# Storing x0 of tiles 1 to 3 in 2 KB runs, with the transposes of tiles 2 and 3 at earlier units

## The diff under test

For tiles 1 to 3 the layout in `x0t` changes. Partition 64 u + 2 f + h now holds field f for the four places d = 8 h + 4 u + 0..3, 512 numbers that stand next to each other in `x0_dram`. Before, partition 16 f + d of column block q held 128 numbers of one place. PE makes the new layout with eight matmuls against the identity, each with every eighth column of `emb` as its weights, in place of four transposes. The store of such a tile is four DMAs with runs of 2 KB, 264 in all, where it was three with runs of 512 B, 1,056 in all. Tile 0 keeps its form. Tile 2 is transposed ahead of unit 1 of layer 2 of pair 2, tile 3 ahead of unit 3 of layer 2 of pair 4; both stood at unit 5.

```diff
-TRANSPOSE_AT, DENSE_AT, MLP3_AT = 5, 4, 1
+TRANSPOSE_AT, DENSE_AT, MLP3_AT = {2: 1, 3: 3}, 4, 1
...
-        STORES = 3
+        FIRST_STORES, STORES = 3, 4
...
-            sp.wait_ge(x0_stored, 16 * STORES)
+            sp.wait_ge(x0_stored, 16 * FIRST_STORES)
...
                 if p % 2 == 0:
-                    sp.wait_ge(x0_stored, 16 * STORES * (p // 2 + 1))
+                    sp.wait_ge(x0_stored, 16 * (FIRST_STORES + STORES * (p // 2)))
...
             def store_x0(tile):
                 act.wait_ge(x0t_ready, tile + 1)
-                base = tile * X0ROWS * ROW
+                base, rest = tile * X0ROWS * ROW, X0ROWS - 2 * FIELDS
+                if tile == 0:
+                    for row in (0, FIELDS):
+                        act.dma_start(bass.AP(x0_dram, base + row * ROW, [[P, P], [8 * ROW, 4], [1, P]]), x0t[:, :, :]).then_inc(x0_stored, 16)
+                    act.dma_start(bass.AP(x0_dram, base + 2 * FIELDS * ROW, [[P, rest * DIM], [1, P]]), x0t[0:rest * DIM, 0, :]).then_inc(x0_stored, 16)
+                    return
                 for row in (0, FIELDS):
-                    act.dma_start(bass.AP(x0_dram, base + row * ROW, [[P, P], [8 * ROW, 4], [1, P]]), x0t[:, :, :]).then_inc(x0_stored, 16)
-                rest = X0ROWS - 2 * FIELDS
-                act.dma_start(bass.AP(x0_dram, base + 2 * FIELDS * ROW, [[P, rest * DIM], [1, P]]), x0t[0:rest * DIM, 0, :]).then_inc(x0_stored, 16)
+                    act.dma_start(bass.AP(x0_dram, base + row * ROW, [[CH, 2], [PC, 2 * FIELDS], [1, CH]]),
+                                  x0t.rearrange("p q b -> p (q b)")).then_inc(x0_stored, 16)
+                for up in range(2):
+                    act.dma_start(bass.AP(x0_dram, base + 2 * FIELDS * ROW + up * CH, [[PC, 2 * rest], [1, CH]]),
+                                  x0t[HID * up:HID * up + 2 * rest, :, :].rearrange("p q b -> p (q b)")).then_inc(x0_stored, 16)
...
                 pe.wait_ge(x0t_ready, tile)
+                if tile > 0:
+
+                    for n in range(DIM // 2):
+                        d = 4 * (n % 2) + n // 2
+                        op = pe.matmul(t_ps[HID * (d // 4):HID * (d // 4 + 1), d % 4, :], emb[:, tile % 2, d:FIELDS * DIM:DIM // 2], ident[:, :],
+                                       start=True, stop=True)
+                    op.then_inc(x0_transposed, 1)
+                    return
```

More of the change, by code:

```diff
@@ L541, in store_x0 @@
                 act.wait_ge(x0t_ready, tile + 1)
-                base = tile * X0ROWS * ROW
-                for row in (0, FIELDS):
-                    act.dma_start(bass.AP(x0_dram, base + row * ROW, [[P, P], [8 * ROW, 4], [1, P]]), x0t[:, :, :]).then_inc(x0_stored, 16)
-                rest = X0ROWS - 2 * FIELDS
-                act.dma_start(bass.AP(x0_dram, base + 2 * FIELDS * ROW, [[P, rest * DIM], [1, P]]), x0t[0:rest * DIM, 0, :]).then_inc(x0_stored, 16)
+                base, rest = tile * X0ROWS * ROW, X0ROWS - 2 * FIELDS
[4 more added lines that the diff above has]
+                    return
+                for row in (0, FIELDS):
+                    act.dma_start(bass.AP(x0_dram, base + row * ROW, [[CH, 2], [PC, 2 * FIELDS], [1, CH]]),
[3 more added lines that the diff above has]
+                                  x0t[HID * up:HID * up + 2 * rest, :, :].rearrange("p q b -> p (q b)")).then_inc(x0_stored, 16)
             def copy_x0(tile):
                 act.wait_ge(x0_transposed, tile + 1)
-                act.wait_ge(x0_stored, 16 * STORES * tile)
+                act.wait_ge(x0_stored, 16 * (FIRST_STORES + STORES * (tile - 1)))
                 act.activation(x0t[:, :, :], t_ps[:, :, :], ACT.Copy).then_inc(x0t_ready, 1)
@@ L805, in _ @@
                     job(0, p + 1)
-                    job(2, p, middle={TRANSPOSE_AT: lambda: transposes(t + 1)})
+                    job(2, p, middle={TRANSPOSE_AT[t + 1]: lambda: transposes(t + 1)})
                 else:
```

## What the kernel has to compute

```python
e = stack([tbl_f[ids[:, f]] for f in range(32)], axis=1)      # (512, 32, 16)
x0 = xk = e
for W in (W0, W1, W2):                                        # (32, 32 or 64, 64)
    xk = relu(einsum('bmd,bhd,mhk->bkd', x0, xk, W))
    outs.append(sum(xk, axis=2))
h = concatenate([concatenate(outs, axis=1), dense_ctx], axis=1)
h = maximum(h @ W_top1 + b_top1, 0)
h = maximum(h @ W_top2 + b_top2, 0)
y = h @ W_top3
```

## Baseline

| | |
|---|---|
| time, median of 3 runs | 375.78 us (375.56 to 376.06) |
| profiled execution | 375.35 us, span 373.5 us |
| PE busy | 337.8 us (90%) |
| DVE busy | 298.7 us (80%) |
| POOL busy | 293.5 us (79%) |
| ACT busy | 106.6 us (29%) |
| queue q1 (loads) | 23,962 packets, 71.44 MB |
| queue q10 (ACT's, stores of x0 among it) | 14,346 packets, 5.36 MB |
| HBM traffic | 217 GB/s over the span |

### Profiler output for the unedited kernel

One profiled execution on the slowest core, in us unless ns is written; L12 is line 12 of the kernel. 1 busy time (PEld: TensorE's weight loads), 2 busy tenths in 40 slices (PEclk: granted clock), 3 DMA queues, 4 the chain that ended last, 5 costly groups with the idle time before them and its releaser, 6 DMA issues.

```text
span 373.5 us, 4537 instructions
## 1 busy us (share of the span) xinstructions
PE 337.8 (90%) x1774; PEld 142.9 (38%) x1774; DVE 298.7 (80%) x169; ACT 106.6 (29%) x207; POOL 293.5 (79%) x159
## 2 busy tenths in 40 slices
PE   5776878998997699999997899999998999998996
PEld 5666622332321133533341234433422344332445
DVE  6961159889985999899959999899689988995810
ACT  0002224247005500561037002630291016405102
POOL 5777787779988999889988998898366954699740
PEclk9896999999999999999999999999999999999999
DMA  6796999999799999999799999997999999900000
GB/s 151 180 275 172 216 256 251 250 214 278 204 246 248 248 256 259 252 246 239 185 243 241 249 251 260 260 261 194 246 248 247 249 250 251 252 26 1 0 2 0
DMA packets 42009, 78.03 MB, mean 209 GB/s; under 512 B 16227, under 2 KB 24688, under 8 KB 41922
## 3 DMA queue, kind: packets, MB, share of 16 engines
q1 hardware_dynamic: 23962, 71.44, 77.6%
q10 hardware_dynamic: 14346, 5.36, 5.8%
q0 software_dynamic: 3680, 0.95, 2.2%
HBM read 75.56 MB, written 5.35 MB: 217 GB/s over the span
## 4 chain that ended last, share of the span: by engine, by line
PE 53%; POOL 19%; issue 8%; DMA 8%; DVE 7%; ACT 3%; SPq 1%; ACTq 0%; DVEq 0%
PE y_ps L658 43%; POOL emb L374 10%; POOL pz L397 9%; DMA ring<-x_dram 6%; DVE z L451 4%; PE m_ps L745 2%; PE m_ps L736 2%; ACT x_ps L521 2%; DMA emb<-in_tbl,idx 1%; DVE z L424 1%; ACT xdup L527 1%; DVE z L447 1%; PE x_ps L678 1%; PE m_ps L737 1%; PE t_ps L688 1%
## 5 line engine op out<-in xcount | busy, mean ns | idle before, releaser
L451 DVE TENSOR_TENSOR z<-x_ps,ring 128x2048 f32<-128x2048 f32 x83 | 184.2, 2280 | 4.2 <-PE y_ps L658 3.5
L397 POOL TENSOR_TENSOR pz<-xdup,ring 128x2048 f32<-128x2048 f32 x36 | 163.2, 4567 | 29.0 <-ACT xdup L527 21.3
L658 PE MATMUL y_ps<-z,wl 128*64 128x512 f32 x736 | 168.9, 595 | 12.1 <-DVE z L451 6.0
L374 POOL DMA_INDIRECT emb<-in_tbl,idx x115 | 129.4, 1125 | 36.5 <-issue 34.1
L658 PEld LDWEIGHTS y_ps<-z,wl 128*64 128x64 f32 x736 | 51.0, 137 | 115.9 <-issue 99.9
L424 DVE TENSOR_TENSOR z<-left,ring 128x2048 f32<-128x2048 f32 (+1 forms) x24 | 49.5, 2080 | 32.6 <-DMA ring<-x_dram 16.8
L658 PE MATMUL y_ps<-pz,wl 128*64 128x512 f32 x288 | 68.2, 594 | 1.8 <-POOL pz L397 1.7
L521 ACT ACTIVATE x_ps<-y_ps 64x512 f32<-64x512 f32 x64 | 36.5, 570 | 90.8 <-PE y_ps L658 90.0
L658 PE MATMUL y_ps<-z,w0s 128*64 128x512 f32 x160 | 36.9, 598 | 6.6 <-DVE z L424 6.6
L658 PEld LDWEIGHTS y_ps<-pz,wl 128*64 128x64 f32 x288 | 20.1, 137 | 44.4 <-issue 34.5
L527 ACT ACTIVATE xdup<-y_ps 64x512 f32<-64x512 f32 x60 | 35.5, 591 | 0.9
(11 more groups left out here) (59 smaller groups left out, 122.6 us busy)
## 6 DMA issues: line engine op xcount, KB each, us to landing
ring<-x_dram SPq DMA_DIRECT2D x122, 512.0 KB, 16.5
left<-x_dram SPq DMA_DIRECT2D x7, 512.0 KB, 13.2
x_dram<-x0t ACTq DMA_DIRECT2D x8, 256.0 KB, 3.3
emb<-in_tbl,idx POOLq DMA_INDIRECT x115, 7.6
w_h<-in_L_rec_W ACTq DMA_DIRECT2D x2, 512.0 KB, 12.5
wl<-w_h SPq DMA_DIRECT2D x4, 256.0 KB
wt<-in_W_top SPq DMA_DIRECT2D x2, 384.0 KB, 6.6
w_h<-in_L_rec_W ACTq DMA_DIRECT2D x2, 336.0 KB, 15.3
```

What stands on the lines that cost most here:

```text
L374: pool.indirect_dma_start(out=emb[:, tile % 2, DIM * t:DIM * (t + 1)], out_offset=None, in_=tables[t], in_offset=bass.IndirectOffsetOnAxis ...
L397: pool.tensor_tensor(out=pz[:, unit.index % PZR, :, :], in0=xdup[:, source.spread, None, :].broadcast_to([P, UNIT, PC]), in1=ring[:, slot, ...
L451: op = dve.tensor_tensor(out=z[:, unit.index % ZR, :, :], in0=x_ps[:, source.spread, None, :].broadcast_to([P, UNIT, PC]), in1=ring[:, slo ...
L658: op = pe.matmul(y_ps[HID * c:HID * (c + 1), bank, :], weights, products[:, CH * c:CH * (c + 1)], start=start, stop=stop)
```

## Forecast, written ahead of the run

Away from start and tail, engines close together bound the kernel, x_dram loads at 247 to 251 GB/s. Gains of 2, 1.6 and near 0.2 us for tiles 1 to 3 made 3.8: 375.8 becomes 372.0 us, range 369.3 to 375.0.

## On the chip

Change in run time: +9.9%.

| | before | after |
|---|---|---|
| time | 375.67 us (374.30 to 376.06, 4 runs) | 412.79 us (410.64 to 414.35, 4 runs) |
| ratio | | 1.099, 95% interval 1.093 to 1.105 |
| profiled execution, span | 375.35 us, 373.5 us | 414.35 us, 412.5 us |
| DVE busy | 298.7 us | 314.3 us |
| PE busy | 337.8 us | 349.2 us |

The kernel became slower by a tenth, where 1% faster was forecast. The page's slices of the kernel after are 10.3 us each. Against the same lines of before they show three holes in place of three dents: slice 10 (93 us), slices 18 to 19 (186 us) and slices 27 to 28 (278 us), and beside the first (slices 9 and 10) and two to three slices behind the other two PE falls idle and its clock drops.

A forecast was written before the change was run, and what follows sets the result against it.

The forecast's parts named there:

- a landing of 22.5 us for tile 1: Before the change, tile 1's stores share DMA engines with loads and take 16.7 to 22.5 us to land.
- about 6 us: Predicted landing time of tile 1's store (22.5/4), if its fewer packets take turns with load packets.
- the 41.3 us that the load queue waited: Load queue time before the change, as loads of pairs 2, 4, 6 wait for stores of tiles 1 to 3; 14.2 us at worst.
- The sentence for the other side: Strongest way to slower: early store fights loads, bubbles stay, PE pays 4.8 us, half in its critical stretch; 378 us; slower 0.10.
- The bubbles: Stretches around the stores of tiles 1 to 3 where loads have drained and DMA share falls; about 3 us lost each.
- two bubbles go: Claim that faster or earlier stores remove two of the three gaps in DMA use and shrink the third.
- 3.8 us: Predicted total gain: 2 us at tile 1, 1.6 at tile 2, near 0.2 at tile 3.
- 1.2 us extra a tile: Predicted added PE time for eight matmuls replacing four that took 0.66 us.
- a wait of 1.2 us for tile 3's last gather: Tile 3's transposes move to 245.6 us, but the last gather lands at 246.8 us, so PE waits about 1.2 us.
- the 7 us counted: Predicted earlier start of tile 2's store from its new position; tile 3's was put at some 2 to 3 us.

## Afterwards

### Why the prediction was wrong

**The main cause.** The new store of tiles 1 to 3 writes to DRAM with an access pattern whose first dimension is 2, and by its DMA share it ran on two of the 16 DMA engines. The stores of tiles 2 and 3 then took 15.0 and 14.0 us from issue to the loads that wait for it, where it had taken 5.1 and 4.3 us. The kernel took 412.8 us instead of 375.7 us. With each large store issued as two DMAs of 64 partitions, same runs of 2 KB and same bytes, it took 374.3 us, a ratio of 0.995 to the kernel before (interval 0.991 to 0.9998). With the transposes put back to their old positions and the new store kept it took 414.0 us, and the new positions with the old stores took 376.0 us. For the two engines there are two readings of the traces: a DMA share of 0.11 to 0.15 of 16 engines while tile 2's store ran nearly alone (two engines are 0.125), and packet counts that fit 12 completion packets a tile after (2 + 2 + 4 + 4) and 72 with halves (4 x 16 + 2 x 4). No view shows the engines one by one, and why a first dimension of 2 went with two engines and one of 64 did not is not shown.

**The step that failed.** The prediction counted packets, 264 in place of 1,056, and from a landing of 22.5 us for tile 1 worked out a quarter, "about 6 us". That took for granted that the packets would be spread over the engines as before. A quarter of the packets on an eighth of the engines is twice as many for each engine, and each of them is four times as large. Tile 1's store took 26.1 us from its first issue to the loads behind it (24.2 us before), and not 6. The diff had the 2 in plain sight, and the 41.3 us that the load queue waited for these stores told how dear it would be. The sentence for the other side, an early store that fights the loads for 378 us, named neither the mechanism nor the size.

**The rest of the 39 us of span.** The two longer stores are 19.6 us. Loads that come late then push layer 0's products on DVE into POOL's products: three of them took 7.6, 4.0 and 4.3 us longer than alone, and this line grew from 49.5 to 65.4 us. That is not 16 us of the loss: the stretches between the starts of the loads in which these stalls lie lost 5.2 and 6.5 us beyond the longer stores. The longest of DVE's operations, 9.85 us, ended 2.2 us after POOL's second one, about its normal length of 2.28 us, as if it had stood still through the rest of POOL's first operation and the whole of its second. The next time DVE came in between POOL's two: its first ended 2.2 us after POOL's first, and POOL's second took 6.55 us. What makes the one engine wait for the other is not shown. What is left is the idle time and the lower PE clock behind the holes (mean granted clock 0.929 against 0.986) and tile 1's delay. This division is read from the traces; only the store was taken away by itself, and all the rest went with it.

**The bubbles.** It was right that about 3 us of DMA time went missing at each tile before: against a share of 1.04, 20 us around tile 1's store had 0.90 (2.8 us lost), 27 us around tile 2's had 0.91 (3.5 us) and 15 us around tile 3's had 0.84 (3.0 us). That faster stores would make two bubbles go was wrong even with the stores in halves. With each large store as two DMAs the bubble of tile 1 went (share 1.00), though its store took 12.0 us from its first issue to the loads and not 6. Those of tiles 2 and 3 grew, to shares of 0.74 and 0.62 over 27 and 15 us, about 8 and 6 us by the same reckoning. The load queue was through with the pair before at 164.2 and 238.1 us, the stores were issued only at 169.2 and 243.9 us, and so it waited 9.5 and 10.3 us. PE was busy all through both stretches. With the halved stores at the old positions the shares were lower than before as well, 0.65 and 0.77 in the very stretches that had 0.91 and 0.84.

In that trace the loads of pairs 2, 4 and 6 started 9.0, 4.9 and 6.3 us earlier than in the kernel before. The stores cannot be given the credit: the old stores with the new positions alone started them 4.5, 6.3 and 9.1 us earlier, and in both traces the loads themselves moved faster than in the kernel before, at 283 and 268 GB/s against 246 from 183 to 186 us.

The size of the gain was too large as well. Forecast were 3.8 us. Halved stores with the new positions give a ratio of 0.995 (about 1.7 us), which hardly clears the noise, and at the old positions nothing that can be measured (ratio 1.010, interval 1.000 to 1.021). The traces suggest why DMA time given back is worth little: other engines stand right behind it. From 178 to 254 us, in the kernel before and in the one with halved stores (PE, PEld, DVE, ACT, POOL, clock, DMA share, GB/s):

```profile
178.00:254.00 76.00, 72.57 (x351) 26.93 (x349) 68.85 (x36) 24.72 (x47) 69.38 (x33) 1.00 1.00 245
```

```profile
178.00:254.00 76.00, 75.48 (x377) 28.67 (x375) 72.02 (x37) 25.27 (x48) 69.38 (x33) 1.00 0.95 252
```

PE is busy 75.5 of 76 us, 2.9 us more than in the kernel before, and the DMA share is 0.95 where it was 1.00: in this stretch the loads no longer set the pace, PE does.

**The transposes.** Eight matmuls in place of four transposes were put at 1.2 us extra a tile, and a wait of 1.2 us for tile 3's last gather was added. PE's timeline of the changed kernel has them at

```profile
271.32 1.13 PE L698 MATMUL t_ps<-eye,emb 128*64 128x128 f32 x16
```

so they cost 0.47 us more than the 0.66 us of before, and the matmuls ahead end as they begin (266.17 + 5.32 = 271.49 us): no wait for the gathers. The lead of the earlier position of tile 2 was smaller than the 7 us counted. PE was through at 177.9 us, but ACT copied only at 180.6 us, behind the last work of layer 0 that began at 179.5 and 180.1 us.

### What to carry to other kernels

Before counting packets of a changed DMA, look at the first dimension of the pattern it writes by. Here the runs became four times as long, and with a leading 2 in that pattern the stores of tiles 2 and 3 still took 15.0 and 14.0 us to the loads behind them instead of 5.1 and 4.3, at a DMA share of 0.11 to 0.15. Where a layout asks for such a dimension, try one DMA for each of its values: with 64 in front both took 4.5 us, and the kernel 374.3 us instead of 412.8 us. And where one transfer gates the queue that feeds all engines, look at when it is issued as well as at how long it takes: here its added length was paid in full (19.6 us), and as much again was lost around it.

### What the runs showed of the hardware

- A store of 256 KB in 2 KB runs with a first dimension of 2 ran as on two of 16 DMA engines: the DMA share was 0.11 to 0.15 in tile 2's stores and 0.12 in tile 3's (280 to 287 us). The same bytes as two DMAs with a first dimension of 64 ran at a share of 0.62 (245.5 to 248.5 us), and the packet counts fit 16 engines. Writing a first dimension of 128 as two levels 2 x 64 that are contiguous in memory changed nothing (14,346 packets both ways, 377.2 us).
- Behind two such stores the issuing queue was held: two more small DMAs took 13.5 us to issue for tile 1, whose stores began beside running loads (DMA share 0.64 from 88 to 94 us and 0.13 from 94 to 98 us), and 5.4 and 4.1 us for tiles 2 and 3, where the loads had drained (0.15 and 0.13). Issued ahead of the large ones they took 0.6 us.
- A DVE product of two SBUF operands (2.28 us at the median) took up to 9.85 us beside two POOL products in a row and ended 2.2 us behind them. At another place one took 6.31 us, ended 2.2 us behind the first POOL product, and the second POOL product took 6.55 us instead of 4.56 at the median.
